# Graph stage of a four-layer graph network: decay factors by way of DRAM, and a last product on array quarters

## The chip, the cores and the metric

The kernel runs on one core of a Trainium2 chip. The metric is the device time of one execution in microseconds (us). The time before is 1333.43 us, the median of three runs (1332.13 to 1334.1).

The names of the engines in what follows: PE is TensorE (matmul), PEld its weight loads, DVE is VectorE, ACT is ScalarE, POOL is GpSimd, SP is SyncE, which here issues the DMAs of the graph stage.

## The reference

The input `x` has 32 graphs of 256 nodes with 128 features, `adj` 32 adjacency matrices of 256x256. Four layers follow one another, each with a layer norm ahead and a residual around it:

```python
x = x + _L0_gnn_ref(_layernorm(x), adj, ...)   # mean over neighbours, relu
x = x + _L0_ffn_ref(_layernorm(x), ...)        # slice attention around a two-way state-space scan
x = x + _L1_gnn_ref(_layernorm(x), adj, ...)   # graph attention
x = x + _L1_ffn_ref(_layernorm(x), ...)        # LSTM-like recurrence over the 256 nodes
```

The second layer is the one that the change is about. It pools the nodes of a graph into 64 slices, and runs over the slices as over time:

```python
dt = jax.nn.softplus(dt + dt_bias)
dA = jnp.exp(dt * -jnp.exp(A_log))                       # decay factor of each step and head
h = h * dA_t[:, :, None, None] + dBx_t                   # forward, and on the flipped sequence
ys = jnp.einsum('bhpn,bn->bhp', h, C_t)
...
yg = y * jax.nn.silu(z)                                  # gate, then rms norm
out = yg @ out_w.T                                       # 512 features
out = jnp.einsum('bhgc,bhng->bhnc', ot, sw)...           # slices back to nodes
return out @ out_w.T + out_b                             # 512 -> 128 features
```

Eight heads, 64 slices, both directions: the scan is 16 short sequences of 64 steps for each graph.

## The kernel before

Two graphs make a pair, and there are 16 pairs. `prepare` loads and folds the weights; `graphs` runs the first three layers over the pairs; `recurrence` runs the fourth over the 256 nodes of all graphs, after `graphs` is done, by way of a DRAM scratch for x.

`graphs` is a software pipeline written out by hand. Its stages belong to four phases: `gnn` (first layer), `slc` (slice attention), `hyd` (the state-space part and the way back to the nodes), `att` (third layer). In turn k of the loop the engines work on pair k of gnn, k-1 of slc, k-2 of hyd and k-3 of att (`LAG`), and a stage with a `+` in the table `ORDER` on one pair earlier still. `ORDER` sets, for each engine, the order in which the stages are issued in a turn; each engine executes in that order, and semaphores (`Signals.at`, `give`) hold it where a result is not there yet. The first and last turns are unrolled with the stages that have a pair; the turns between are a loop. All buffers but x itself exist once, so a stage also waits until the pair before has been read.

The state-space part stands in `hyd`. The partitions hold 2 graphs x 64 slices (steps s of the scan). The kernel writes each short scan as a matrix over (s, t): for each head the row s starts with the amount dt at t = s + 1 and is multiplied by the decay factor of t at each step. One `tensor_tensor_scan` on VectorE (L772) does this for 8 heads x 64 steps at once. Its two operands are

- `seed`, made on GpSimd (L1142): a constant mask of starts times dt;
- the decay factors of step t, the same in all 64 rows s of a graph. GpSimd makes `rep` (L1133), a mask that keeps the factor of row t-1 in column t, and TensorE multiplies it by a block matrix of ones (L1324), which sums over the rows and so spreads the factors to all 64 partitions. The scan reads them from a PSUM bank (bank4 backward, bank5 forward).

There is one such chain for each direction (`starts_bw`, `decay_bw`, `scan_bw`, and `_fw`). `mix` multiplies the scanned matrices by C·B (`cb`), adds both directions and the skip diagonal (L783, L788 on VectorE; L1157, L1160 on GpSimd), and `hyd.y` (L1337) multiplies by x: 16 matmuls of 64x64x64, each on one quarter of the array; the graph picks the row half and the bank, the head the column half. VectorE gates (L793), TensorE multiplies by the hydra output weight (`hyd.out`, L1354), ScalarE copies the result into `outb` (L1025).

The last product is `hyd.token_rows` (L1364): it multiplies `outb` by the final weight. `outb` is a tile of 128 x (4, 2, 128) that was zeroed once; for each head pair m and graph b it holds the 64 slices of the even head in columns 0 to 63 of partitions 0 to 63, those of the odd head in columns 64 to 127 of partitions 64 to 127, and zeros elsewhere. So a full matmul of 128x128x128 gives the rows of both heads, with half of its products zero. `hyd.add` (L1372, L808) brings the slices back to the nodes.

Dependencies that the prediction follows: `project_z` on TensorE (L1281) waits for scan_bw, since it writes the bank that held the backward factors; `hyd.y` waits for `mix`; `slc_dve.rows`, `att_dve.rows` and the rest of a turn on VectorE come behind `hyd.add`.

Of the kernel before, what the change touches and what calls it, by code (L numbers as in the profile page):

```python
# [24 lines left out]
F32 = mybir.dt.float32  # L25
# [15 lines left out]
NEG_INF = -9000000000000000.0  # L41
STEPS = 4
# [3 lines left out]
CONST_PARTS = {"ident": 128, "fold": 128, "block": 128, "prev": 64, "starts": 64, "next_rev": 64, "starts_rev": 64, "diag": 64}  # L46


def constants():
    p = np.arange(128)[:, None]  # L50
    q = np.arange(128)[None, :]
    t = np.arange(64)[None, :]
# [6 lines left out]
        "block": p // 64 == q // 64,  # L59
        "prev": s == t - 1,  # L60
        "starts": t == s + 1,
        "next_rev": s == 64 - t,
        "starts_rev": t == 64 - s,
        "diag": s == t,
# [21 lines left out]
def started(i):  # L86
# [19 lines left out]
    "hyd_pe": ["bc_dt", "x", "decay_bw", "cb_skip", "xT", "decay_fw", "z", "y", "out", "square_sum", "token_rows0",  # L106
               "token_rows1", "x_added"],
# [5 lines left out]
    "hyd_pool": ["x_bias", "starts_bw", "decay_bw", "starts_fw", "decay_fw", "skip_diag", "mix_bw", "mix_diag", "squares_half", "squares_sum", "rms"],  # L113
# [34 lines left out]
        gnn.stats att.stats att.add""",  # L148
    "tensor": """
        hyd.out+ hyd.squares+ slc.pooled1+ hyd.token_rows+ slc.states+ hyd.add+ slc.statesT+ slc.sharesT+  # L150
        hyd.project_bc slc.norm att.norm hyd.project_x slc.logits0 gnn.norm att.bilinear slc.logits1 gnn.hidden0
        att.values0 att.values1 att.logits0 att.logits1 slc.logits2 hyd.decay_bw gnn.hidden1 slc.logits3 hyd.cb
        hyd.transpose gnn.messages0 hyd.decay_fw hyd.project_z att.weights0 att.weights1 slc.pooled0
        gnn.messages1 hyd.y att.out""",
    "scalar": """
        att.elu+ slc.pooled1+ hyd.token_rows+ slc.statesT+ slc.sharesT+ hyd.conv_bc hyd.exp_dt hyd.activate_bc
        att.norm slc.norm gnn.adjacency hyd.conv_x gnn.norm att.bilinear hyd.decay slc.logits0 gnn.hidden0
        att.values0 att.values1 hyd.activate_x att.logits0 gnn.hidden1 slc.logits1 hyd.cb hyd.transpose att.exp0
        att.logits1 att.exp1 hyd.gate att.weights0 att.weights1 slc.logits2 hyd.gated slc.logits3 hyd.out
# [275 lines left out]
LAYER_NORMS = ("gnn", "slc", "att")  # L435


def graphs(nc, t_in, w, bank, X, x3_dram, first_x_loaded, x_loaded, large_loaded):

    with ExitStack() as ctx:  # L440
        def sb(name, shape, dt=F32):
# [1320 lines left out]
```

## Time and profile before

| | us |
|---|---|
| median of 3 runs | 1333.43 |
| profiled execution | 1329.19 |
| its span | 1327.4 |
| TensorE busy | 1148.1 |
| VectorE busy | 942.1 |
| ScalarE busy | 553.0 |
| GpSimd busy | 349.5 |

The profiled execution is one execution of the program; its own time is 1329.19 us, and the span, from its first to its last instruction, is 1327.4 us. Times inside it count from the start of the span. A timeline row gives the start, the length, engine, source line, operation, the output and inputs by the program's names, and in brackets how long the engine had been idle before and what ended that. Where a row has a count (x4), the length is that of the whole group of instructions. A matmul in float32 appears as two instructions. Matmuls are pipelined, and their ends are modelled, so one group's end and the next one's start overlap a little.

### The profile page before, as it was taken

Reading aid. Unit: us, or ns where it says so; the run is one execution under the profiler, and the core shown is the slowest. Engines: PE = TensorE matmul, PEld = TensorE weight load, DVE = VectorE, ACT = ScalarE, POOL = GpSimd, SP = SyncE. Lnnn points to the kernel's source line nnn. Section 1 sums busy time; section 2 is a strip of 40 time slices with the busy share of each in tenths; the row PEclk is TensorE's granted clock in tenths of the full one; section 3 lists DMA queues with packets and bytes.
Section 4 is the critical chain, followed back from the end, with each engine's and each line's share of the span. In section 5 each row is a group of like instructions: output and inputs, shape, how many; then the busy total and the mean of one; then the engine's idle time right before and its main releaser. Section 6 shows DMA issues by size and latency. Waiting matters only on the chain. (4 is left out here: it accounts for less than half of the span.)

```text
span 1327.4 us, 34832 instructions
## 1 busy us (share of the span) xinstructions
PE 1148.1 (86%) x10705; PEld 880.7 (66%) x10705; DVE 942.1 (71%) x3723; ACT 553.0 (42%) x1899; POOL 349.5 (26%) x379
## 2 busy tenths in 40 slices
PE   5589999999999999999999998478888888888886
PEld 2358778878878878877887887255555555555554
DVE  1477898898888888889889765256666666666665
ACT  0144554455455454445445444233333333333333
POOL 1134433434443443343343433000000000000000
PEclk9999999999999999999999999789999999999999
DMA  8210011001101101101100000000000000000000
GB/s 264 77 33 1 8 34 40 31 9 40 40 0 40 40 0 40 40 4 36 40 30 10 25 25 25 13 16 18 20 20 16 20 20 16 20 20 16 20 20 13
DMA packets 52503, 39.63 MB, mean 30 GB/s; under 512 B 5095, under 2 KB 49259, under 8 KB 52460
## 3 DMA queue, kind: packets, MB, share of 16 engines
q1 hardware_dynamic: 46564, 30.95, 7.7%
q10 hardware_dynamic: 5896, 8.15, 2.0%
q8 instruction: 22, 0.36, 0.1%
q14 instruction: 21, 0.17, 0.0%
HBM read 30.70 MB, written 8.39 MB: 29 GB/s over the span
## 5 line engine op out<-in xcount | busy, mean ns | idle before, releaser
L1698 PEld LDWEIGHTS bank<-h_parts,v_rec 128*128 128x128 bf16 x3840 | 129.9, 96 | 187.3 <-DVE h_parts L1571 178.0
L1698 PE MATMUL bank<-h_parts,v_rec 128*128 128x32 f16 x3840 | 164.4, 178 | 89.9 <-DVE h_parts L1571 89.9
L1680 PE MATMUL bank<-v_rec 128*128 128x384 bf16 x759 | 165.5, 327 | 0.0
L1643 POOL TENSOR_TENSOR rstd<-var,root 128x1 f32<-128x1 f32 x64 | 34.7, 542 | 412.5 <-DVE var L1538 412.5
L1281 PEld LDWEIGHTS bank<-statesT,w_in 128*128 128x128 f32 x1152 | 134.7, 193 | 8.2 <-issue 8.0
L1616 ACT ACTIVATE factor<-bank 128x32 f32<-128x32 f32 x256 | 51.7, 202 | 209.4 <-PE bank L1698 209.4
L1281 PE MATMUL bank<-statesT,w_in 128*128 128x128 f32 x1152 | 137.4, 276 | 0.0
L1565 DVE TENSOR_TENSOR_SCAN cell<-factor,addend 128x64 f32<-128x64 f32 x256 | 74.7, 292 | 86.0 <-ACT addend L1618 72.2
L1115 POOL TENSOR_TENSOR shares<-expo,ssum 128x512 f32<-128x512 f32 x64 | 70.1, 1096 | 155.9 <-DVE ssum L663 155.9
L1571 DVE TENSOR_TENSOR h_parts<-o_gate,tanh_c 128x32 f16<-128x32 f32 x256 | 49.2, 192 | 76.1 <-ACT tanh_c L1622 76.1
L1622 ACT ACTIVATE tanh_c<-cell 128x32 f32<-128x32 f32 x256 | 58.8, 230 | 79.6 <-DVE cell L1565 79.6
L1672 PE MATMUL bank<-rowsT,u_rec 128*128 128x128 f32 x384 | 91.2, 321 | 0.4 <-ACT rowsT L1610 0.4
L1680 PEld LDWEIGHTS bank<-v_rec 128*128 128x128 bf16 x759 | 69.9, 98 | 18.9 <-issue 0.3
L1244 PE MATMUL bank<-w_logits,rowsT_slc 128*128 128x512 f32 x128 | 67.4, 609 | 1.3 <-ACT rowsT_slc L912 0.7
L1253 PE MATMUL bank<-shares,rows_slc 128*128 128x512 f32 x128 | 61.7, 604 | 2.5 <-POOL shares L1115 2.5
L1372 PE MATMUL bank<-spread,sharesT 128*128 128x128 f32 x512 | 60.7, 277 | 0.8 <-ACT spread L1032 0.8
L1142 POOL TENSOR_TENSOR seed<-consts,dtv 128x512 f32<-128x512 f32 x32 | 33.4, 1044 | 105.3 <-DVE dtv L739 105.3
L1354 PE MATMUL bank<-gated,w_out 128*128 128x128 f32 x512 | 59.9, 275 | 1.0 <-DVE gated L793 1.0
L654 DVE TENSOR_REDUCE ssum<-expo 128x8 f32<-128x512 f32 x64 | 43.3, 677 | 23.9 <-ACT expo L941 23.9
L1354 PEld LDWEIGHTS bank<-gated,w_out 128*128 128x128 f32 x512 | 58.5, 192 | 1.1 <-issue 1.1
L1372 PEld LDWEIGHTS bank<-spread,sharesT 128*128 128x128 f32 x512 | 58.5, 192 | 1.0 <-ACT spread L1032 1.0
L1672 PEld LDWEIGHTS bank<-rowsT,u_rec 128*128 128x128 f32 x384 | 57.9, 191 | 0.7 <-ACT rowsT L1610 0.7
(227 smaller groups left out, 2575.6 us busy)
## 6 DMA issues: line engine op xcount, KB each, us to landing
adj_a<-in_adj SPq DMA_DIRECT2D x16, 512.0 KB, 3.8
adj_t<-in_adj SPq DMA_DIRECT2D x16, 512.0 KB, 4.5
x_scratch<-X SPq DMA_DIRECT2D x32, 128.0 KB, 1.9
x_in<-x_scratch SPq DMA_DIRECT2D x64, 64.0 KB, 1.8
out<-x_out SPq DMA_DIRECT2D x64, 64.0 KB
w_in<-in_in_wT ACTq DMA_DIRECT2D x1, 2336.0 KB, 14.0
w_out<-in_hy_out_wT ACTq DMA_DIRECT2D x1, 1024.0 KB, 12.2
consts<-in_consts SPq DMA_DIRECT2D x1, 352.0 KB
```

The source lines that it names most:

```text
L1115: Q.tensor_tensor(heads(shares[:, n, :]), heads(expo[:, n % 2, :]), broadcast(ssum[:, 1, n, :], 2, G), ALU.mult).then_inc(*s["slc_pool"].g ...
L1244: T.matmul(bank[3 - n % 2][:, :], rowsT["slc"][:, n * 128:(n + 1) * 128], w["logits"][:], start=True, stop=True).then_inc(*slc.give(f"logi ...
L1253: last = T.matmul(bank[3 - b][:, :], rows["slc"][:, 2 * b + k, :], shares[:, 2 * b + k, :], start=(k == 0), stop=(k == 1))
L1281: last = T.matmul(psum[:, (j % KT) * 128:(j % KT + 1) * 128], w["in"][:, k, j * 128:(j + 1) * 128], statesT[:, k, :], start=(k == 0), stop ...
L1354: last = T.matmul(bank[4][:, m * 128:(m + 1) * 128], w["out"][:, k, m * 128:(m + 1) * 128], gated[:, k, :], start=(k == 0), stop=(k == KT ...
L1372: last = T.matmul(bank[4][:, n * 128:(n + 1) * 128], sharesT[:, m, n * 128:(n + 1) * 128], spread[:, n // 2, m, :], start=(m == 0), stop=( ...
L1565: V.tensor_tensor_scan(out=cell[:].rearrange("p b e -> p (b e)"), data0=factor[:].rearrange("p b e -> p (b e)"), data1=addend[:].rearrange ...
L1616: S.activation(factor[:, :, 1], part[0], ACT.Sigmoid).then_inc(*rec.give(f"i{k}"))
L1622: S.activation(tanh_c[:], cell[:, :, 1], ACT.Tanh).then_inc(*rec.give(f"tanh_c{k}"))
L1672: last = T.matmul(gates[q % 2][g][:, 0:C], w["u"][:, g * F:(g + 1) * F], rowsT[:, q % 2, :], start=True, stop=False, skip_group_check=True)
L1680: T.matmul(bank[6][:, C:4 * C], w["v"][:, 0, 0:F], w["v"][:, n, :], start=True, stop=True)
L1698: last = T.matmul(gates[q % 2][g][:, k * B:(k + 1) * B], w["v"][:, share, g * F:(g + 1) * F], h_parts[:, part, :], start=False, stop=True, ...
```

## The change

The change has three parts.

1. The decay factors take another way. The rep products on GpSimd, the block products on TensorE and their masks go. TensorE transposes the 128x16 tile dt·A to 16x128 (`turn_dt`), ScalarE takes its exponential into `decay_row` (16 x 128), SP stores that in a DRAM scratch, whose line for each graph has a place for 2 directions x 8 heads x 65 numbers, and SP loads each graph's line back to 64 partitions at once by a broadcast (`dec`, 128 x 1044). The place t = 0 of each head is never stored and stays zero: the scratch is cleared once, from a zeroed `dec`, ahead of the first turn, and that zero separates one head from the next. A head is therefore 65 wide (`LINE`), and the backward direction reads the line from its end. The scans take both operands from SBUF.

2. The last product runs on quarters of the array. `outT` is a plain copy of the result of `hyd.out`, without zeros; 16 matmuls of 64x64x128 take the place of 8 of 128x128x128. For graph b = 1 the heads of a pair change places, since a quarter's output partitions then differ; the slice logits of the second graph and the `pooled` copies swap the heads of each pair to match.

3. The table `ORDER` is new on all engines. The set of stages is the same, but for the decay stages (`hyd.decay_bw` and `_fw` on TensorE and GpSimd go, `hyd.turn_dt` on TensorE, `hyd.decay_out` and `hyd.decay_in` on SP are new). `project_z` no longer waits for scan_bw.

```diff
+LINE = G + 1
+DECAY_LINE = 2 * H * LINE + 4
...
     "sync": """
-        gnn.stats att.stats att.add""",
+        gnn.stats att.stats hyd.decay_out hyd.decay_in att.add""",
...
     "gpsimd": """
-        hyd.starts_fw+ hyd.decay_fw+ slc.logits1+ hyd.diag+ slc.logits2+ hyd.mix+ slc.logits3+ hyd.square_sums+
-        slc.pooled0+ hyd.squares+ hyd.bias slc.stats att.stats gnn.stats hyd.starts_bw hyd.decay_bw""",
+        slc.stats gnn.stats att.stats hyd.bias hyd.starts_bw hyd.starts_fw slc.logits1 hyd.diag slc.logits2
+        hyd.mix slc.logits3 hyd.square_sums slc.pooled0 hyd.squares""",
...
+                def store_decay(i):
+                    if isinstance(i, int) and i == 0:
+                        sp.wait_ge(decay_cleared, 16)
+                    sp.wait_ge(*s["hyd_act"].at("decay", i))
+                    lines = decay_dram[bass.ds(i, 1), :, 0:2 * H * LINE].rearrange("o b (k t) -> k (o b) t", t=LINE)
+                    sp.dma_start(lines[:, :, 1:LINE], decay_row[:].rearrange("k (b t) -> k b t", b=2)).then_inc(decay_stored, 16)
+
+                def load_decay(i):
+                    sp.wait_ge(decay_stored, i * 16 + 16)
+                    if started(i - 1):
+                        sp.wait_ge(*s["hyd_dve"].at("scan_fw", i - 1))
+                    for b in range(2):
+                        sp.dma_start(dec[b * 64:(b + 1) * 64, :], decay_lines[bass.ds(2 * i + b, 1)].to_broadcast([64, DECAY_LINE])
+                                     ).then_inc(decay_loaded, 16)
+
+                sp.wait_ge(cleared, CLEARED)
+                sp.dma_start(decay_lines, dec[0:2 * NP, :]).then_inc(decay_cleared, 16)
...
                         dve.wait_ge(*s["hyd_pool"].at(f"starts_{way}", i))
-                        dve.wait_ge(*s["hyd_pe"].at(f"decay_{way}", i))
+                        dve.wait_ge(decay_loaded, i * 32 + 32)
+
                         line = seed[:, e].rearrange("p h t -> p (h t)")
-                        V.tensor_tensor_scan(out=line, data0=bank[5 - e][:, :], data1=line, initial=0.0, op0=ALU.mult, op1=ALU.add
+                        factors = dec[:, 2 * H * LINE:H * LINE:-1] if e else dec[:, 0:H * LINE]
+                        V.tensor_tensor_scan(out=line, data0=factors, data1=line, initial=0.0, op0=ALU.mult, op1=ALU.add
...
                 def hyd_decay(i):
-                    act.wait_ge(*s["hyd_dve"].at("dt_a", i))
-                    if started(i - 1):
-                        act.wait_ge(*s["hyd_pool"].at("decay_fw", i - 1))
-                    S.activation(DECAY, DT_A, ACT.Exp).then_inc(*hyd.give("decay"))
+                    act.wait_ge(*s["hyd_pe"].at("dt_turned", i))
+                    if started(i - 1):
+                        act.wait_ge(decay_stored, i * 16)
+                    S.activation(decay_row[:], bank[6][0:2 * H, 384:512], ACT.Exp).then_inc(*hyd.give("decay"))
...
                 def hyd_out(i):
-                    act.wait_ge(*s["hyd_pe"].at("out", i))
-                    src = bank[4][:, :].rearrange("p (m b g) -> p m b g", m=KT, b=2)
-                    for half in (0, 64):
-                        last = S.copy(outb[half:half + 64, :, :, half:half + 64], src[half:half + 64])
-                    last.then_inc(*hyd.give("out"))
+                    evacuate(outT[:].rearrange("p m b g -> p (m b g)"), bank[4][:, :], "hyd", "out", i)
...
                 Q.memset(cb[:, G + 1:G + 2], 0.0).then_inc(cleared, 1)
-                Q.memset(outb[:], 0.0).then_inc(cleared, 1)
+                Q.memset(dec[:], 0.0).then_inc(cleared, 1)
...
+                def hyd_turn_dt(i):
+                    pe.wait_ge(*s["hyd_dve"].at("dt_a", i))
+                    T.transpose(bank[6][0:2 * H, 384:512], DT_A, ident).then_inc(*hyd.give("dt_turned"))
...
                 def hyd_z(i):
-                    pe.wait_ge(*s["hyd_dve"].at("scan_bw", i))
+                    if started(i - 1):
+                        pe.wait_ge(*s["hyd_dve"].at("x", i - 1))
                     project(bank[4], range(KT)).then_inc(*hyd.give("z"))
...
                     pe.wait_ge(*s["hyd_act"].at("out", i))
                     pe.wait_ge(*s["hyd_dve"].at("mean_square", i))
-                    for b in range(2):
-                        for m in range(KT):
-                            last = T.matmul(bank[5 + b][:, m * 128:(m + 1) * 128], outb[:, m, b, :], w["fin"][:, m, :], start=True, stop=True)
-                        last.then_inc(*hyd.give(f"token_rows{b}"))
+                    pe.nop(nofuse=True)
+
+                    for m in range(KT):
+                        for b in range(2):
+                            for e in range(2):
+                                side = (e + b) % 2
+                                last = T.matmul(bank[5 + b][side * 64:(side + 1) * 64, m * 128:(m + 1) * 128],
+                                                outT[e * 64:(e + 1) * 64, m, b, :], w["fin"][e * 64:(e + 1) * 64, m, :], start=True, stop=True)
+                    last.then_inc(*hyd.give("token_rows"))
```

How the instructions stand now is shown at three places. The first is VectorE in the second half of a turn of the loop, around `hyd.add` (the row that adds bank4 to X). Before:

```order
L551 BN_STATS stats_gnn<-X 128x6
L806 REGISTER_ALU
L807 ISA
L808 ISA
L808 TENSOR_TENSOR X<-X,bank4 128x512
L557 ISA
L560 BN_AGGR moments_gnn<-stats_gnn 128x2 x4
L562 REGISTER_ALU
L565 TENSOR_SCALAR var_gnn<-moments_gnn 128x4
L812 ISA
L551 BN_STATS stats_att<-X 128x6
```

After:

```order
L581 BN_AGGR moments_gnn<-stats_gnn 128x2 x4
L583 REGISTER_ALU
L586 TENSOR_SCALAR var_gnn<-moments_gnn 128x4
L829 REGISTER_ALU
L830 ISA
L831 ISA
L831 TENSOR_TENSOR X<-X,bank4 128x512
L835 ISA
L572 BN_STATS stats_att<-X 128x6
```

The moments and variance of gnn moved from behind `hyd.add` to ahead of it; gnn's statistics, which stood just ahead of it, now stand near the start of the turn.

The second is TensorE from the last product's end of a turn on: the rows before it are the pooling of the second graph (`slc.pooled1`), those behind it `slc.states`. Before:

```order
L1345 MATMUL bank6<-ones,sq_sum 128x1 x2
L1253 MATMUL bank2<-shares,rows_slc 128x512 x2
L1364 MATMUL bank5<-w_fin,outb 128x128 x4
L1364 MATMUL bank6<-w_fin,outb 128x128 x4
L1261 MATMUL bank3<-w_states,pooled 128x65 x4
```

After:

```order
L1356 MATMUL bank6<-ones,sq_sum 128x1 x2
L1268 MATMUL bank2<-shares,rows_slc 128x512 x2
L1371 REGISTER_ALU
L1372 REGISTER_ALU
L1379 MATMUL bank5<-w_fin,outT 64x128 x2
L1379 MATMUL bank6<-w_fin,outT 64x128 x2
L1379 MATMUL bank5<-w_fin,outT 64x128 x2
L1379 MATMUL bank6<-w_fin,outT 64x128 x2
```

Its place is the same. The two row halves write one bank in a row (x2), then the other bank follows.

The third is SP in the loop. Before:

```order
L532 DMA adj_t<-in_adj 128x4x256
L535 ISA
L537 ISA [waits att_dve]
L537 DMA x3_scratch<-X 128x2x128
L537 ISA
L537 DMA x3_scratch<-X 128x2x128
```

After:

```order
L535 DMA adj_t<-in_adj 128x4x256
L546 ISA
L548 ISA [waits hyd_act]
L548 DMA decay_scratch<-decay_row 16x2x64
L551 ISA
L553 ISA [waits decay_stored]
L555 ISA [waits hyd_dve]
L555 DMA dec<-decay_scratch 64x1044
L555 ISA
L555 DMA dec<-decay_scratch 64x1044
L538 ISA
L540 ISA [waits att_dve]
```

The store and the two loads of the decay factors stand between the adjacency load and the store of x (x3), and the loads wait for the store to land.

## Rows read from the trace of the kernel before

**Rows 1.** Stretches: us; busy us (count) of PE, PEld, DVE, ACT, POOL; PEclk, DMA.
```profile
412.60:460.54 47.94, 46.32 (x349) 38.56 (x347) 40.95 (x132) 23.55 (x50) 19.45 (x19) 1.00 0.08 27
860.60:1327.40 466.80, 368.20 (x5111) 245.53 (x5111) 282.83 (x1600) 169.00 (x1089) 35.14 (x69) 0.98 0.07 18
```

**Rows 2.** Timeline, graph stage: the turns' marks and the ring's rows.
```profile
125.56 0.96 PE L1298 MATMUL bank<-w_in,statesT 128*128 128x16 f32 x8
...
408.95 0.69 DVE L808 TENSOR_TENSOR X<-X,bank 128x512 f32 x1 [0.17 <-issue]
...
440.25 0.68 DVE L788 TENSOR_TENSOR mix<-mix 128x512 f32<-128x512 f32 x1
...
441.07 0.69 PE L1337 MATMUL bank<-mix,xtok 64*64 64x64 f32 x32
...
456.88 0.69 DVE L808 TENSOR_TENSOR X<-X,bank 128x512 f32 x1 [0.17 <-issue]
...
748.07 0.96 PE L1298 MATMUL bank<-w_in,statesT 128*128 128x16 f32 x8
```

**Rows 3.** Timeline, TensorE: last product and one decay product.
```profile
401.39 1.95 PE L1364 MATMUL bank<-w_fin,outb 128*128 128x128 f32 x16
...
426.65 1.02 PE L1324 MATMUL bank<-rep,consts 128*128 128x512 f32 x2
```

**Rows 4.** Timeline, VectorE, between hyd.add and mix.
```profile
409.55 0.37 DVE L560 BATCH_NORM_AGGREGATE moments_gnn<-stats_gnn 128x2 f32<-128x6 f32 x4
...
410.14 0.87 DVE L551 BATCH_NORM_STATS2 stats_att<-X 128x6 f32 x4
...
416.99 0.28 DVE L749 SCALAR_TENSOR_TENSOR bT<-th,cx 64x128 f32<-64x128 f32 x1 [0.48 <-ACT th L988]
...
431.01 0.17 DVE L764 TENSOR_TENSOR skip<-bank,skip_D 128x8 f32<-128x8 f32 x1 [0.34 <-ACT cb L1009]
...
433.26 0.69 DVE L832 SCALAR_TENSOR_TENSOR e_t<-bank,leak 128x512 f32<-128x512 f32 x1 [0.50 <-ACT leak L1055]
```

**Rows 5.** Timeline, VectorE beside GpSimd; then L841 and L573: ns min/median/max.
```profile
435.38 1.27 POOL L1157 TENSOR_TENSOR mix<-seed,cb 128x512 f32<-128x512 f32 x1
435.75 0.93 DVE L850 TENSOR_SCALAR amax<-amax 128x2 f32<-128x2 f32 x1
...
436.59 1.21 DVE L772 TENSOR_TENSOR_SCAN seed<-bank,seed 128x512 f32<-128x512 f32 x1
...
436.73 1.27 POOL L1160 TENSOR_TENSOR mix<-mix,diag 128x512 f32<-128x512 f32 x1
...
L841 DVE CUSTOM_DVE_ANT_0 e_t<-e_t,mask x64: 412/426/1481, 140.5 to 846.8; 128x256 f32<-128x256 f32 x64
...
L573 DVE TENSOR_SCALAR rows_att<-X,moments_att,rstd_att x64: 336/342/348, 125.6 to 833.1; 128x127 f32 x44, 128x127 f32<-128x127 f32 x20
```

**Rows 6.** Timeline, VectorE: dt_a and the first scan, a middle and the last turn.
```profile
420.50 0.17 DVE L742 TENSOR_TENSOR dtv<-dtv,neg_A 128x16 f32<-128x16 f32 x1
...
429.45 1.22 DVE L772 TENSOR_TENSOR_SCAN seed<-bank,seed 128x512 f32<-128x512 f32 x1
...
799.36 0.17 DVE L742 TENSOR_TENSOR dtv<-dtv,neg_A 128x16 f32<-128x16 f32 x1
...
805.91 1.22 DVE L772 TENSOR_TENSOR_SCAN seed<-bank,seed 128x512 f32<-128x512 f32 x1
```

**Rows 7.** DMA issues: count, KB each, median us from issue to landing.
```profile
adj_a<-in_adj SPq DMA_DIRECT2D x16, 512.0 KB, 3.8
adj_t<-in_adj SPq DMA_DIRECT2D x16, 512.0 KB, 4.5
x_scratch<-X SPq DMA_DIRECT2D x32, 128.0 KB, 1.9
```

**Rows 8.** Timeline, start of the graph stage.
```profile
34.17 5.59 SPq L527 DMA_DIRECT2D adj_a<-in_adj  x2
...
34.38 0.95 POOL L1100 MEMSET outb<- 128x1024 f32 x1
```

More of the change, by code:

```diff
@@ L154 @@
[L154 removed]
+        hyd.add+ slc.statesT+ slc.sharesT+ hyd.project_bc slc.norm att.norm hyd.project_x slc.logits0
+        att.bilinear gnn.norm att.values0 hyd.turn_dt slc.logits1 att.values1 att.logits0 gnn.hidden0
+        slc.logits2 hyd.cb gnn.hidden1 slc.logits3 att.logits1 hyd.transpose att.weights0 gnn.messages0
+        hyd.project_z slc.pooled0 att.weights1 gnn.messages1 hyd.y att.out hyd.out hyd.squares slc.pooled1
+        hyd.token_rows slc.states""",
     "scalar": """
[L156 removed]
@@ L157 @@
-        att.norm slc.norm gnn.adjacency hyd.conv_x gnn.norm att.bilinear hyd.decay slc.logits0 gnn.hidden0
-        att.values0 att.values1 hyd.activate_x att.logits0 gnn.hidden1 slc.logits1 hyd.cb hyd.transpose att.exp0
-        att.logits1 att.exp1 hyd.gate att.weights0 att.weights1 slc.logits2 hyd.gated slc.logits3 hyd.out
+        hyd.gated+ att.elu+ hyd.out+ slc.pooled1+ hyd.token_rows+ slc.statesT+ slc.sharesT+ hyd.conv_bc att.norm
+        hyd.exp_dt hyd.activate_bc slc.norm gnn.adjacency hyd.conv_x att.bilinear hyd.decay att.values0 gnn.norm
@@ L160 @@
+        hyd.activate_x att.values1 slc.logits0 att.logits0 gnn.hidden0 hyd.cb gnn.hidden1 slc.logits1 att.exp0
+        att.logits1 hyd.transpose att.exp1 hyd.gate att.weights0 slc.logits2 att.weights1 slc.logits3
         slc.pooled0""",
     "vector": """
-        att.inverse+ slc.sum3+ slc.inverse3+ gnn.degree1+ att.out+ att.negative+ gnn.scale1+ hyd.squares+
-        gnn.mixed1+ gnn.add+ att.elu+ att.add+ slc.norms+ slc.states+ slc.stats slc.moments gnn.stats hyd.add+
-        gnn.moments att.stats att.moments slc.rows att.rows gnn.rows att.mask hyd.conv_bc hyd.activate_bc hyd.dt
@@ L165 @@
-        slc.max0 slc.minus_max0 hyd.conv_x slc.max1 slc.minus_max1 hyd.activate_x slc.sum0 att.leaky0
-        slc.inverse0 slc.max2 att.masked0 att.minus_max0 hyd.scan_bw hyd.skip slc.minus_max2 slc.sum1
-        gnn.degree0 att.leaky1 slc.inverse1 att.masked1 att.minus_max1 hyd.scan_fw hyd.mix_fw gnn.scale0
-        slc.max3 gnn.mixed0 hyd.gate hyd.mix slc.minus_max3 slc.sum2 hyd.gated slc.inverse2""",
+        gnn.degree1+ gnn.scale1+ gnn.mixed1+ att.out+ att.negative+ gnn.add+ hyd.squares+ gnn.stats att.elu+
@@ new lines @@
+        att.add+ slc.norms+ slc.states+ slc.stats slc.moments gnn.moments hyd.add+ att.stats att.moments
+        slc.rows att.rows gnn.rows hyd.conv_bc att.mask hyd.activate_bc hyd.dt slc.max0 hyd.conv_x
+        slc.minus_max0 slc.max1 hyd.activate_x slc.minus_max1 slc.sum0 att.leaky0 slc.inverse0 slc.max2
+        att.masked0 att.minus_max0 hyd.scan_bw slc.minus_max2 hyd.skip slc.sum1 att.leaky1 gnn.degree0
+        slc.inverse1 att.masked1 att.minus_max1 hyd.scan_fw gnn.scale0 slc.max3 gnn.mixed0 hyd.mix_fw hyd.gate
```

89 lines of the change are left out of this document (38 added, 51 removed).

## The prediction

> **What bounds the kernel now.** I read the stretches first. The recurrence, from 860.6 us to the end, takes 466.8 us, and the diff does not touch it; only the graph stage ahead of it can move [rows 1]. The bc_dt products (L1298) mark its turns: from 125.56 to 748.07 there are 13, 47.89 us each on average [rows 2]. In one of them, 47.94 us long, TensorE is busy 46.32 us, VectorE 40.95, ScalarE 23.55, GpSimd 19.45, at full clock [rows 1].
>
> TensorE looks like the bound, but the timeline shows that it is not alone. VectorE's last addition of mix (L788) starts at 440.25 and lasts 0.68, so it ends at 440.93; the product y that reads it (L1337) starts at 441.07 [rows 2]. It is just in time. From y on TensorE feeds the rest of the turn up to hyd.add on VectorE (L808) at 456.88: 15.81 us. From the hyd.add before, at 408.95, VectorE needs 31.98 us to the end of mix [rows 2]. The two halves make a ring: 31.98 + 0.14 + 15.81 = 47.93, the turn. So what TensorE saves between hyd.add and y is worth nothing unless VectorE gets faster there too; what it saves between y and hyd.add counts in full. That splits the change.
>
> **TensorE, part by part, in one steady turn.** Removed: two decay products (L1324), in which two instructions each take 1.02 [rows 3], 2.04 together. Added: one transpose of 16 columns of dt, which I bound by 0 and by one such product, 1.02, and take at 0.15. All of it lies in VectorE's half of the ring and counts zero.
>
> The last product (L1364, L1379 after) lies in the other half. Its 8 matmuls of 128 rows stream 8 x 128 columns in 1.95 [rows 3]; the new one has 16 matmuls on quarters of the array, 16 x 128 columns. Four at once would be half of 1.95, 0.98. The nearest row is y itself: 16 quarter matmuls of 64 columns, 8 x 128 in sum, in 0.69 [rows 2], so twice that for the new product, 1.38. Ends: 0.69 if issue alone counts, 3.9 one by one. I take 1.15: gain 0.8, counted in full.
>
> In y the two row halves of the array write two banks (bank4 + b); the new product sends both row halves to one bank, side by side in partitions, and no row of before shows that. The Trainium skill ("PSUM — Partial Sum Buffer", section "PSUM bank collisions raise a hardware error") quotes AWS: "different row tiles are not able to access the same PSUM bank at the same time". If that makes them take turns, pairs alone overlap: rival B below.
>
> The evacuation ahead of it becomes one copy instead of two on ScalarE; the product pooled1 stands between out and it in both orders and covers the copy: 0. The copies of pooled with another order of heads move as many elements: 0.
>
> **VectorE between hyd.add and mix.** Its work stays, its order changes. gnn's moments and var, which delay att's stats from 409.55 to 410.14, now stand ahead of hyd.add: -0.55. The wait of 0.48 for tanh at bT is filled by the mask, which moves behind conv_bc. The wait of 0.34 at skip goes, since minus_max2 stands ahead of it. The wait of 0.50 at leaky1 goes, since on ScalarE exp0 no longer stands behind cb and xtok [rows 4]. Together -1.87. The scans get 520 elements for 512: +0.02 each.
>
> Against it stands contention with GpSimd. L850, two elements wide, lasts 0.93 while GpSimd's mix (L1157) runs from 435.38 to 436.65 [rows 5]. L841, which reads two tiles of SBUF, takes 0.43 mostly and up to 1.48 [rows 5]. The scans took their factors from PSUM and ran beside L1160 at 1.21, undisturbed [rows 5]; now both their operands lie in SBUF. The Trainium skill ("SBUF — State Buffer", section "Who interferes with whom") says that a VectorE instruction with two SBUF inputs contends with a GpSimd instruction that reads SBUF; the two forms of L841 agree, and by that rule scan_fw pays up to the 1.27 of L1160. scan_fw was ready 0.14 ahead of L1160: first come it pays 0, else 1.27 [rows 5]. I take 0.4. The bias on GpSimd moves from the end of the turn to beside the layer-norm rows (L573); these were never longer than 0.348 [rows 5], but no bias stood beside them. Ends 0 and 1.05 (what L841 loses); I take 0, for they have one tile as source. Two products on GpSimd (rep) go; VectorE read PSUM beside them: 0.
>
> **The decay factors by way of DRAM.** Now dt_a (L742) starts at 420.50 and the first scan at 429.45, 8.78 after its end, with nothing waited for [rows 6]. The new path: transpose, exp, store, two loads. dt_a ends 0.77 earlier by the gains ahead of it (not 1.03, as tanh itself takes 0.25 more), 419.9. TensorE has four other groups ahead of the transpose; I bound its delay by 0 and 1.5 and take 1.0; with transpose and exp of some 0.6 the factors stand at 421.5, and SP issues at 421.7. The store (8 KB) is bound by the 1.9 of 128 KB below and the 4.5 of the slower adjacency load above, as it has short pieces; I take 1.9. The loads are 2 x 261 KB; 512 KB land in 3.8 or 4.5 [rows 7], and I take 4.2, and 0.7 for SP's wake-up and second issue: 428.5. The scan is reached at 419.9 + 8.78 = 428.7. Slack 0.2, as good as none. Ends: 3.8 for the loads, no stall; 9.0, one after the other, a stall of 4.6. I take 0.3. Behind the waits on SP stand only the x3 store, due 20 us later, and the next turn's adjacency loads behind it: 0.
>
> Sum of a turn: VectorE's half -1.87 + 0.04 + 0.4 + 0.3 = -1.13; TensorE's half -0.8; ring 47.93 - 1.93 = 46.0. TensorE's busy time would be 46.32 - 2.04 - 0.8 + 0.15 = 43.6, under that: it waits at y for what VectorE does not save. VectorE's 41 us stay under it too.
>
> **The whole.** 13 x 1.93 = 25.1. Edges: the turn from 748 has the same ring, -1.7. The last turn with hyd work has less cover: 799.36 to 805.91, 6.4 after dt_a's end [rows 6], where the trip needs 7.7 without the delay on TensorE: +1.3; its last product stands exposed, -0.8, and the copy ahead of it, half of two, -0.5: 0.0. The first such turn (84 to 125) lacks the same cover: +1.3 and -1.5, -0.2. Start: SP issued the first adjacency load at 34.17; now it waits for GpSimd's memset, 34.38 to 35.33 [rows 8], and issues a clearing store of 131 KB ahead: 1.2 + 0.5 of issue, and 0.3 of shared queues: +2.0. Edges +0.1, total -25.0.
>
> The profiled execution took 1329.19, its span of 1327.4 and 1.8 around it: 1304.2 after. The median of the runs, 1333.43, lies 4.24 above it: 1308.4; I say 1308.
>
> **Rivals.**
> A. The DRAM trip is late. For: slack 0.2. Against: transfers of that size land in time. If the loads go one after the other it is 4.6 late and the ring is 47.93 - 1.87 + 0.04 + 0.4 - 0.8 + 4.6 = 50.3: 13 x 2.4 and 9 at the edges, 1373. It turns slower from 2.2 late. Chance 0.05. Milder, 1.3 late, the ring is 47.0: 1321; 0.15.
> B. Quarters of one bank take turns: the product stays at 1.95, ring 46.8: 1319; 0.15. At the end of 3.9 it is 1344; 0.02.
> C. Contention eats VectorE's gain: scan_fw 1.27, rows 1.05, and no stall for DRAM as that is then covered; ring 47.93 - 1.87 + 0.04 + 2.32 - 0.8 = 47.6: 1329, seen in full at 0.03; half of it, 1318, 0.1.
> D. All goes well: no stall, no contention, product 0.98: ring 45.1, 1297; 0.13.
> The forecast, 1308, has 0.37.
>
> **How the numbers follow.** The likeliest case alone is 1302 to 1314. D below, B, half of C and mild A above are within 8 in 10: 1297 to 1323. A measurement of this kernel can tell 0.2%, 2.7 us, from no change. Faster: forecast, D, B's first, C, mild A: 0.91. Slower: the ends of A and B, 0.07. Same: 0.02, out of C and mild A where they meet the old time.
>
> **What would show it.** Turns of 46.0 between bc_dt products; the last product at 1.15 (B if 1.95); under 0.5 of idle before scan_bw, ended by a DMA (A if 1.5 or more); scan_fw at 1.24 (C if over 2); no wait left at bT, skip and leaky1; TensorE waiting for mix before y; ScalarE's first cast 2 us later. The prediction is wrong where a turn is over 47, or where the ring closes over another wait than these.

## The result and the profile after

| | before | after |
|---|---|---|
| median of 4 runs, us | 1332.78 | 1312.96 (1311.84 to 1315.37) |
| ratio | | 0.9854, 95% interval 0.9836 to 0.9873 |
| profiled execution, us | 1329.19 | 1315.37 |
| its span, us | 1327.4 | 1313.6 |

The kernel became 1.46% faster: 19.8 us by the medians. Run a second time beside other kernels (`changed_again`, below) it took 1314.0, ratio 0.9876, interval 0.9861 to 0.9891. The forecast was 1308, with a range of 1297 to 1323.

The two profiled executions lie only 13.8 us apart: that of before is the shortest of all executions of before, that of after the longest of its four. So I read the profiles stretch by stretch, and take the profile of `changed_again` (span 1310.4) as a second witness for the edges.

Two stretches of after answer to [rows 1], with the same columns: a steady turn, and the recurrence.

```profile
406.45:452.61 46.16, 44.19 (x362) 36.87 (x360) 41.15 (x131) 23.04 (x49) 17.92 (x17) 1.00 0.14 40
848.50:1313.60 465.10, 368.69 (x5111) 245.56 (x5111) 283.19 (x1597) 169.02 (x1089) 34.34 (x64) 0.98 0.06 18
```

The turn is 46.16 us for 47.94; TensorE has 2.1 us less to do and VectorE no less. The recurrence does the same work as before.

The timeline of after has the marks of the turns and the rows of the ring, as in [rows 2]; L831 is hyd.add, L811 mix, L1348 y, L1379 the last product, L1313 the bc_dt product.

```profile
129.59 0.96 PE L1313 MATMUL bank<-w_in,statesT 128*128 128x16 f32 x8
...
402.80 0.69 DVE L831 TENSOR_TENSOR X<-X,bank 128x512 f32 x1 [0.41 <-PE bank L1388]
...
432.87 0.68 DVE L811 TENSOR_TENSOR mix<-mix 128x512 f32<-128x512 f32 x1
...
433.70 0.69 PE L1348 MATMUL bank<-mix,xtok 64*64 64x64 f32 x32 [0.73 <-DVE mix L811]
...
442.05 1.10 PE L1379 MATMUL bank<-w_fin,outT 64*64 64x128 f32 x32
443.08 2.00 PE L1276 MATMUL bank<-w_states,pooled 128*128 128x65 f32 x16
...
448.95 0.69 DVE L831 TENSOR_TENSOR X<-X,bank 128x512 f32 x1 [0.40 <-PE bank L1388]
...
729.47 0.96 PE L1313 MATMUL bank<-w_in,statesT 128*128 128x16 f32 x8
```

VectorE's half, from hyd.add to the end of mix, is 433.55 - 402.80 = 30.75 us (31.98 before), then 0.15, and TensorE's half, from y to hyd.add, 15.25 (15.81 before). They sum to 46.15. TensorE now waits 0.73 us for mix ahead of y, where before it showed no wait.

The 13 turns between the same marks took 599.88 us for 622.51. All stretches, by the profiles; "again" is `changed_again`:

| stretch | forecast | after | again |
|---|---|---|---|
| start to the first bc_dt product | +2.0 | 84.55 to 88.28, +3.73 | 86.58, +2.03 |
| first turn with hyd work | -0.2 | 41.01 to 41.31, +0.30 | 42.18, +1.17 |
| 13 turns | -25.1 | 622.51 to 599.88, -22.63 | 599.47, -23.04 |
| next turn | -1.7 | 44.94 to 44.47, -0.47 | 46.09, +1.15 |
| from the last such product to the end of X | 0.0 | 64.79 to 68.78, +3.99 | 65.90, +1.11 |
| from there to the end | 0 | 469.60 to 470.88, +1.28 | 470.18, +0.58 |
| sum | -25.0 | -13.8 | -17.0 |

The turns carry out 90% of what was forecast for them. The larger part of what is missing sits at the edges. These sums compare the shortest execution of before with the longest of after; by the medians the kernel lies 4.6 us above the 1308.4 of the forecast, not 11.

### The profile page after: what moved, and what is told of

Read it like the earlier page. It is cut to its first block and busy times, and to the rows that moved or that the text cites. A ratio compares the mean times of both kernels' runs of the same rounds, so it can differ in the third digit from the quotient of the medians.

```text
span 1313.6 us, 35326 instructions
## 1 busy us (share of the span) xinstructions
PE 1118.2 (85%) x10913; PEld 858.7 (65%) x10913; DVE 948.7 (72%) x3723; ACT 545.2 (42%) x1883; POOL 327.3 (25%) x347
## 5 line engine op out<-in xcount | busy, mean ns | idle before, releaser
L1296 PE MATMUL bank<-statesT,w_in 128*128 128x128 f32 x1152 | 137.2, 276 | 0.0
L1296 PEld LDWEIGHTS bank<-statesT,w_in 128*128 128x128 f32 x1152 | 133.4, 193 | 0.0
L1157 POOL TENSOR_TENSOR seed<-consts,dtv 128x520 f32<-128x520 f32 x32 | 33.2, 1059 | 105.8 <-DVE dtv L760 98.8
L1083 ACT ACTIVATE e_t<-e_t,amax 128x256 f32<-128x256 f32 x64 | 31.8, 499 | 64.3 <-DVE amax L873 64.3
```

What stands on the lines that cost most here:

```text
L1296: last = T.matmul(psum[:, (j % KT) * 128:(j % KT + 1) * 128], w["in"][:, k, j * 128:(j + 1) * 128], statesT[:, k, :], start=(k == 0), stop ...
```

## The experiments

Eleven variants ran, and the changed kernel once more. All times are device us; "ratio" is to the kernel before, run on the same chip beside them.

### What each part is worth

Each of the three parts alone, and order and quarters together. In `order_only` the two decay products stand in the new order ahead of `hyd.cb` and `hyd.project_z`, and GpSimd's rep behind each seed:

```diff
-        slc.logits2 hyd.cb gnn.hidden1 slc.logits3 att.logits1 hyd.transpose att.weights0 gnn.messages0
-        hyd.project_z slc.pooled0 att.weights1 ...
+        slc.logits2 hyd.decay_bw hyd.cb gnn.hidden1 slc.logits3 att.logits1 hyd.transpose att.weights0 gnn.messages0
+        hyd.decay_fw hyd.project_z slc.pooled0 att.weights1 ...
```

> The kernel before with the new order alone; decay factors and last product as before. Theory 1, two strands between hyd.add and y, the longer one counts: VectorE's is now 30.76 us (after) against 31.98 (before), but TensorE's, 30.9 less its wait of 0.73 for mix, gets the two decay products back (1.82 from start to start, less 0.11 for the transpose) and is 31.9; with 15.8 from y to hyd.add the turn is 47.7 us, the kernel about 1329. Theory 2, VectorE alone sets that stretch, as the prediction had it: 30.8 + 0.1 + 15.8 = 46.7 a turn, 1317.

In `dram_only`, in the old order, with the transpose behind `slc.logits1`:

```diff
-        ... hyd.project_x slc.logits0 gnn.norm att.bilinear slc.logits1 gnn.hidden0
+        ... hyd.project_x slc.logits0 gnn.norm att.bilinear slc.logits1 hyd.turn_dt gnn.hidden0
```

> The kernel before with the decay factors by transpose, DRAM and loads alone. Theory 1 and 2 alike: VectorE's stretch of 31.98 us is untouched, the turn stays 47.9, and start and the first and last turn lose 1.9 and twice 0.8: about 1336. Rival, TensorE's work is the bound: its 1.7 us less per turn come back in full, 46.2 a turn and 1313. Rival, the loads are late in the steady turn: over 0.5 us of wait for DMA before scan_bw, and the turn longer than 47.9 by that.

`quarters_only` has outT, the 16 quarter products and the heads turned round for the second graph, and nothing else of the change:

> The kernel before with the last product on four array quarters alone. All theories of the ring: the product takes 1.1 us for 1.95, 0.3 of it is lost again to the start of the product and to the wait for spread, so the turn is 47.4 us and the kernel about 1324. Rival, the 0.3 is not due to the product: turn 47.1, 1320.

> The changed kernel with the decay products and GpSimd's rep put back in place of the DRAM path. Theory 1: TensorE's strand of 31.9 us counts, with 15.25 from y to hyd.add: turn 47.1, about 1319, so the DRAM path is worth 0.95 a turn beside the new order although it is worth nothing alone. Theory 2: VectorE's strand counts, turn 46.1 to 46.2 as in the changed kernel, and 1310 as the start is earlier.

| kernel | time | ratio, interval | turn |
|---|---|---|---|
| before | 1332.07 | | 47.93 |
| order_only | 1325.87 | 0.9953, 0.9936 to 0.9969 | 47.39 |
| quarters_only | 1323.43 | 0.9942, 0.9925 to 0.9958 | 47.38 |
| order_and_quarters | 1318.48 | 0.9900, 0.9884 to 0.9917 | 46.84 |
| dram_only | 1344.81 | 1.0100, 1.0084 to 1.0117 | 48.17 |
| changed_again | 1314.00 | 0.9876, 0.9861 to 0.9891 | 46.15 |

Order and quarters add up: 0.54 and 0.55 a turn alone, 1.09 together. The DRAM path does not: alone it costs 0.24 a turn and 1.0% of the time, beside the other two it brings 0.69 a turn. The timeline of `order_and_quarters` shows why; first TensorE, then VectorE (L1322 are the decay products, L1337 is y, L832 leaky1, L594 degree0, L808 hyd.add, L788 mix):

```profile
420.33 1.02 PE L1322 MATMUL bank<-rep,consts 128*128 128x512 f32 x2
...
427.14 1.02 PE L1322 MATMUL bank<-rep,consts 128*128 128x512 f32 x2
...
433.72 1.06 PE L1225 MATMUL bank<-hid,adj_f 128*128 128x129 f32 x8
434.71 0.69 PE L1337 MATMUL bank<-mix,xtok 64*64 64x64 f32 x32
...
403.12 0.69 DVE L808 TENSOR_TENSOR X<-X,bank 128x512 f32 x1 [0.41 <-PE bank L1377]
...
426.21 0.69 DVE L832 SCALAR_TENSOR_TENSOR e_t<-bank,leak 128x512 f32<-128x512 f32 x1 [0.46 <-ACT leak L1053]
427.34 0.16 DVE L594 TENSOR_SCALAR deg<-bank 128x2 f32<-128x2 f32 x1 [0.44 <-PE bank L1225]
...
433.84 0.68 DVE L788 TENSOR_TENSOR mix<-mix 128x512 f32<-128x512 f32 x1
```

Before y stands no wait now: L1225 runs up to it, and mix ends only 0.19 ahead of y (434.52), so both are late together. From hyd.add to y it is 434.71 - 403.12 = 31.59 us, and with 15.25 behind it the turn of 46.84. VectorE waits 0.46 for ScalarE and 0.44 for TensorE's messages (in after, nothing at leaky1 and 0.19 at degree0). ScalarE is late since TensorE gives it cb and the second hid behind the first decay product: it copies hid 20.48 us after hyd.add, for 19.73 in after. There are two strands between hyd.add and y, and each holds up the other. Theory 2, VectorE alone, is out: it said 46.1 to 46.2 here and 46.7 for `order_only`, which took 47.39. Theory 1 has the order of things right (the DRAM path is worth nothing without the new order, and most of what is missing with it), but said 47.1 and 47.7: it added the products to a TensorE strand whose waits for rows and shares do not all stay. Its sizes are 0.3 too high in both.

`dram_only` was to cost 4 us by the theories and cost 12.7. Its profile is 15.0 longer than that of before: 2.8 before the first bc_dt product, 3.2 in the first turn with hyd work (1.7 of that a wait for the DMA at scan_bw), 4.5 over the 13 turns (0.24 in a steady one, 1.0 in two of them), 0.4 in the turn behind, 2.9 from the last bc_dt product to the end of X and 1.2 in the recurrence. In the 13 turns there was one wait for the loads, of 0.21; GpSimd and VectorE there, of `dram_only` (L1178 adds the diagonal to mix, L795 is scan_fw, L806 mix_fw):

```profile
444.02 1.23 DVE L795 TENSOR_TENSOR_SCAN seed<-dec,seed 128x520 f32<-128x520 f32 x1
444.16 2.16 POOL L1178 TENSOR_TENSOR mix<-mix,diag 128x512 f32<-128x512 f32 x1
445.29 1.59 DVE L806 TENSOR_TENSOR mix<-seed,cb 128x512 f32<-128x512 f32 x1
```

and in `order_and_quarters`, where the scan reads its factors from PSUM:

```profile
430.35 1.21 DVE L772 TENSOR_TENSOR_SCAN seed<-bank,seed 128x512 f32<-128x512 f32 x1
430.48 1.27 POOL L1157 TENSOR_TENSOR mix<-mix,diag 128x512 f32<-128x512 f32 x1
```

The scan with both operands in SBUF does contend with GpSimd, but it started 0.14 ahead and GpSimd paid: 2.16 us for 1.27. In the old order mix_fw comes straight behind it, while GpSimd still works, and takes 1.59 instead of the 0.68 it takes in the changed kernel, where four short instructions stand between them and GpSimd, which takes 2.16 there too, has just ended. So the price of the SBUF operand was there, and the new order of `mix_fw` avoids paying it on VectorE in a steady turn. That agrees with the Trainium skill ("SBUF — State Buffer", section "Who interferes with whom"), by which a VectorE instruction with two SBUF inputs contends with a GpSimd instruction that reads SBUF. Here the loser is GpSimd.

### Are four quarters what makes the product short?

```diff
-                                side = (e + b) % 2
+                                side = e
```

and the heads of the second graph not turned round.

> The changed kernel with the last product on the two diagonal quarters of the array alone (each head's 64 rows to the 64 columns of the same side, for both graphs; the heads are not turned round). Theory, four quarters at once make the gain: the product takes 1.95 us again instead of 1.10 and the turn 47.0, about 1324. Rival, the gain is due to the smaller instructions whatever quarter they are in: 1.1 and 1313. Rival, rows of both halves in one bank at once cost time in the changed kernel: here, where each pair shares a bank too, nothing would tell it apart but a product over 1.95.

Measured: 1328.61, ratio 0.9977 (0.9967 to 0.9986), turn 47.02 as the theory said; the time is 4.6 us above its 1324. Of the 14.6 us more than `changed_again`, 11 lie in the 13 turns by the profiles, the rest ahead of them and behind. The timeline of `diagonal_quarters`, TensorE:

```profile
445.61 1.96 PE L1268 MATMUL bank<-shares,rows_slc 128*128 128x512 f32 x4
447.50 1.96 PE L1379 MATMUL bank<-w_fin,outT 64*64 64x128 f32 x32
449.39 2.00 PE L1276 MATMUL bank<-w_states,pooled 128*128 128x65 f32 x16
451.23 3.79 PE L1388 MATMUL bank<-spread,sharesT 128*128 128x128 f32 x32
```

The product is back at 1.96: with two quarters in use it is no faster than the 8 full products with zeros in them, and turning the heads round for one graph is what brings the gain. The same rows settle where 0.2 us of it went. The product ahead lasts 1.89 from start to start and the one behind 1.84; in the kernel before it was 1.80 and 1.73. These 0.1 each are there in `quarters_only` too (1.89 and 1.84), with fast and slow product alike: they belong to the place where quarters stand between products on the whole array, not to a wait for spread, as I had expected for the second. For the 0.1 ahead one rival is left: all three kernels also have a nop (`pe.nop`) in front of the quarter product, and no run takes it out alone. Behind the product there is none.

### The bias beside the layer-norm rows

```diff
-        slc.stats gnn.stats att.stats hyd.bias hyd.starts_bw hyd.starts_fw slc.logits1 hyd.diag slc.logits2
-        hyd.mix slc.logits3 hyd.square_sums slc.pooled0 hyd.squares""",
+        slc.stats gnn.stats att.stats hyd.starts_bw hyd.starts_fw slc.logits1 hyd.diag slc.logits2
+        hyd.mix slc.logits3 hyd.square_sums slc.pooled0 hyd.squares hyd.bias""",
```

> The changed kernel with GpSimd's bias back at the end of its turn. Theory: rows_att takes 1.96 us instead of 1.11 because its first instruction (1.195 instead of 0.34) runs into the bias; beside fin and X behind y that same loss falls into VectorE's wait of 2.2 us for the norms. Turn 45.3 us instead of 46.16, 13 times 0.85 and some at the edges: about 1301. Rival: rows_att is long for another reason, or the loss moves into the stretch from y to hyd.add: turn 46.1, 1313.

The rows of after that gave the theory, timeline and then the durations of the four instructions of the line in that turn (ns min/median/max):

```profile
406.35 1.26 POOL L1147 TENSOR_TENSOR X<-X,out_b 128x512 f32 x1
406.50 1.96 DVE L594 TENSOR_SCALAR rows_att<-X,moments_att,rstd_att 128x127 f32 x4 [0.23 <-POOL rstd_att L1128]
...
L594 DVE TENSOR_SCALAR rows_att<-X,moments_att,rstd_att x4: 332/334/1195, 406.5 to 408.1; 128x127 f32 x4
```

And of `bias_last`:

```profile
400.58 1.11 DVE L594 TENSOR_SCALAR rows_att<-X,moments_att,rstd_att 128x127 f32 x4 [0.23 <-POOL rstd_att L1128]
...
434.77 1.66 POOL L1147 TENSOR_TENSOR X<-X,out_b 128x512 f32 x1
435.44 1.54 DVE L900 SCALAR_TENSOR_TENSOR X<-fin,X 128x512 f32 x1
438.34 0.23 DVE L692 TENSOR_SCALAR norms<-bank 128x4 f32<-128x4 f32 x2 [1.37 <-PE bank L1276]
```

rows_att is back at 1.11. The bias collides with another instruction now, X (L900), which takes 1.54 instead of 0.69, but VectorE waits behind it anyway: 1.37 us for the norms instead of 2.21. The bias itself takes 1.66 there for 1.26; it had started behind an instruction of VectorE (L895, at 434.63). The turn is 45.31 as expected, the time 1303.76, ratio 0.9799 (0.9783 to 0.9815): 9 to 10 us under the changed kernel by the medians, 12 expected. The 13 turns give 11.0 of them by the profiles; the turn behind them, with a granted clock of 0.96, takes 45.38 for 44.47.

### How near was the DRAM trip to being late?

```diff
                     sp.wait_ge(decay_stored, i * 16 + 16)
                     if started(i - 1):
+                        sp.wait_ge(*s["att_act"].at("leak0", i - 1))
+                    if started(i - 1):
                         sp.wait_ge(*s["hyd_dve"].at("scan_fw", i - 1))
```

> The changed kernel with the decay loads held back until ScalarE's leak0 is done, from 418.16 to about 419.4 us in the turn from 406.45, 1.25 later. Theory: the factors land some 0.3 us ahead of scan_bw in the steady turn, so VectorE waits 0.9 to 1.0 for a DMA there and the turn is 47.1 us, the kernel about 1325. Rival, the trip has a slack of over 1.2 us: turn 46.15, 1313. Rival, the wait falls into another one on VectorE (leaky1, degree0) and is partly given back: turn 46.5 to 47.

Measured: 1331.90, ratio 1.0008 (0.9998 to 1.0017), turn 47.27 in the middle. The timeline of `loads_late`, SP's issue and VectorE's scan_bw (L797):

```profile
471.57 1.18 SPq L557 DMA_DIRECT2D dec<-decay_scratch x2
...
476.36 1.24 DVE L797 TENSOR_TENSOR_SCAN seed<-dec,seed 128x520 f32<-128x520 f32 x1 [1.47 <-DMA dec<-decay_scratch]
```

In after the loads leave 3.93 us after dt_a starts, here 5.38: 1.45 later, and VectorE waits 1.22 to 1.64 for them in the 13 turns, 1.47 here. So in a steady turn the trip has at most some 0.2 us to spare. Being 1.4 us late is enough to give back the whole gain: the 13 turns take 613.6 us for 599.9, and the stretch behind the last bc_dt product 72.4 us for 65.9 to 68.8, with a wait of 3.09 for the loads in it. The theory had the turn (47.1) and 1325 for the time, 7 us too low: it had nothing for the last turns.

### The edges

The clearing store behind the first adjacency load:

```diff
                     sp.dma_start(adj_a[:], adj_rows[:, bass.ds(i * TP, TP), :]).then_inc(adj_a_loaded, 16)
+                    if isinstance(i, int) and i == 0:
+                        sp.wait_ge(cleared, CLEARED)
+                        sp.dma_start(decay_lines, dec[0:2 * NP, :]).then_inc(decay_cleared, 16)
...
-                sp.wait_ge(cleared, CLEARED)
-                sp.dma_start(decay_lines, dec[0:2 * NP, :]).then_inc(decay_cleared, 16)
```

> The changed kernel with the clearing store of the decay scratch issued behind the first adjacency load. Theory: the first cast of ScalarE comes 1.9 us earlier against the first layer-norm rows, and the whole kernel with it: about 1311. Rival, the start was longer by the loads of the weights alone: no change, 1313.

ScalarE's first cast starts at 41.06 in after and at 39.22 in `clear_late`, and its last bc_dt product at 771.50 for 773.94. Yet the time was 1313.88, ratio 0.9882 (0.9865 to 0.9898), no better than the changed kernel's. The 2.4 us of the profile are 0.18% and lie within both intervals: the runs show no gain and exclude none of that size. The first cast alone differs by 0.6 us between two executions of the changed kernel (41.06 and 40.48).

TensorE's clock in the last turns, with idle products in its waits (`fill` is called at seven places):

```diff
+                def fill(i, n):
+                    if isinstance(i, int) and i == NP - 1:
+                        pe.wait_ge(*s["slc_act"].at("sharesT3", i))
+                        for _ in range(n):
+                            T.matmul(bank[3][:, :], w["ident"], w["in"][:, 0, 0:512], start=True, stop=True)
```

> The changed kernel with idle products (512 columns, 0.86 us each, into a bank nobody reads) in front of TensorE's waits in the last turn with hyd work and in the last attention stage: 1, 2, 1, 5, 3, 3 and 4 of them. Theory, the granted clock falls because TensorE waits so long there: the last product att.out of the turn goes back from 3.63 us to 2.05, the product with spread from 5.29 to 3.84, bilinear, values and att.out of the last stage get shorter by some 3: 5 to 7 us less, 1306 to 1308. Rival, the clock falls on its own accord or by the other engines: no gain, or a loss where a filler is late, 1313 to 1316.

> The changed kernel as it is, run beside the others: 1313 by all theories, turn 46.15; it shows how far the start and the last turns differ from one execution to the next (last stretch 68.8 us if the lower clock there is no accident).

The stretches of after, of `changed_again` and of `fill_tail` that hold the last turn with hyd work, and the last attention stage of after and of `fill_tail` (columns as in [rows 1]; the granted clock is the third number from the end):

```profile
786.00:814.00 28.00, 23.32 (x205) 21.97 (x204) 13.79 (x30) 8.41 (x19) 6.76 (x6) 0.82 0.15 40
814.00:843.00 29.00, 13.77 (x46) 9.99 (x46) 9.82 (x35) 7.29 (x17) 1.01 (x1) 0.75 0.00 1
```

```profile
786.00:814.00 28.00, 19.14 (x208) 17.76 (x208) 15.62 (x39) 8.50 (x20) 7.58 (x7) 1.00 0.15 43
```

```profile
786.00:814.00 28.00, 24.89 (x222) 20.23 (x223) 15.63 (x40) 8.51 (x20) 7.50 (x7) 1.00 0.15 44
814.00:835.00 21.00, 18.72 (x69) 9.93 (x67) 7.77 (x25) 7.29 (x17) 0.43 (x1) 1.00 0.01 1
```

In after the clock is partly at the lower of its two levels (1.2 for 2.4 GHz) in that turn, and two products show it on the timeline: att.out behind y and the product with spread.

```profile
797.13 0.70 PE L1348 MATMUL bank<-mix,xtok 64*64 64x64 f32 x32 [1.61 <-DVE mix L811]
797.76 3.63 PE L1439 MATMUL bank<-vals,attT 128*128 128x128 f32 x16
...
808.27 5.29 PE L1388 MATMUL bank<-spread,sharesT 128*128 128x128 f32 x32 [1.44 <-ACT spread L1053]
```

The same two in `changed_again`:

```profile
798.12 2.05 PE L1439 MATMUL bank<-vals,attT 128*128 128x128 f32 x16
...
807.05 3.84 PE L1388 MATMUL bank<-spread,sharesT 128*128 128x128 f32 x32 [1.44 <-ACT spread L1053]
```

With nearly the same waits ahead of them they ran at full clock there; instead the fall came a turn earlier, in att.out at 754.48 behind a wait of 2.38 us for mix (3.68 us), and made that turn 46.09 instead of 44.47. In after the same wait of 2.38 stands in that turn, and no fall follows. Nor did the change bring such falls into the turns with hyd work: in before the clock fell in the same turn (0.96 from 748.07 to 793.01), in a decay product and `project_z`. And in the last turn of after it had fallen ahead of att.out already, in the logits of att (L1419) and `project_z` (L1296), which take 1.03 and 3.74 at full clock. First before, then after:

```profile
764.74 1.92 PE L1324 MATMUL bank<-rep,consts 128*128 128x512 f32 x2 [0.67 <-ACT xtok L912]
766.45 4.64 PE L1281 MATMUL bank<-statesT,w_in 128*128 128x128 f32 x32
```

```profile
786.88 1.51 PE L1419 MATMUL bank<-rowsT_att,bil 128*128 128x256 f32 x4
...
789.89 4.20 PE L1296 MATMUL bank<-statesT,w_in 128*128 128x128 f32 x32
```

So the fall follows no single wait, and its place differs from one execution to the next. With the waits filled the clock stays at 1.00 from 786 to 835, the stretch from the last bc_dt product to the end of X takes 61.0 us for 65.9 to 68.8, and the kernel 1306.79, ratio 0.9817 (0.9801 to 0.9834): 6 to 7 us less, as the theory said. Most of that is not a loss that the change had brought. The 4.9 us that `fill_tail` gains in this stretch on `changed_again` all lie behind the last hyd.add (24.3 us for 29.3), and there before took 29.0, at the lower clock as well.

### A faster version

> Bias at the end and the idle products in TensorE's waits together. Both theories: the turn is 45.3 us and the stretch from the last bc_dt product to the end of X 61 to 62 us; the gains add up, 1297.

> The same with the clearing store behind the first adjacency load. If the 2.4 us that its profile alone showed (the last bc_dt product at 771.50 for 773.94) are real, 1295 and 0.18% under the one before; if the start is hidden, no difference.

`bias_and_fill` took 1293.56, ratio 0.9723 (0.9709 to 0.9736), turn 45.31, last stretch 62.0 us; `bias_fill_clear` 1292.98, ratio 0.9718 (0.9704 to 0.9731). That is 20 to 21 us under the changed kernel, more than the two gains by themselves (15 to 17), and 3 us under the 1297 expected; where these 3 us come from is not shown. The late clearing store again moved the profile (last bc_dt product at 760.02 for 762.91) and hardly the runs (0.6 us, inside both intervals). Whether it is worth something stays open.

## Why the prediction was right, and where it was not

**The ring.** It holds: 30.75 + 0.15 + 15.25 = 46.15 against the forecast of 46.0. What TensorE saved behind y counted, and y waits for mix.

**"All of it lies in VectorE's half of the ring and counts zero."** For TensorE's removed products this step failed as a statement on worth. I had let VectorE's half shrink by 1.1 us and asked only whether TensorE's total busy time stayed under the turn (43.6 of 46.0). The busy time of a turn was the wrong test: between hyd.add and y alone TensorE has next to nothing to give, and `order_and_quarters` shows that without the DRAM path 0.69 of the 1.23 us is lost. Since all parts came together, the error did not show in the time.

**VectorE's terms.** From hyd.add to att's stats I took -0.55 and it was -0.40 (0.79 for 1.19 us). The wait at bT went as forecast, -0.57 for -0.48; skip, leaky1 and the rest up to mix gave -0.91 for -0.84, though a new wait of 0.19 came in at degree0; pairs of dependent instructions set apart between dt_a and scan_bw gave 0.20 that I had not counted. The rows cost +0.85, where I had taken 0 with 1.05 as the other end: my ground, one tile as source, was wrong, for rows_att is such an instruction and its first one took 1195 ns for some 340. The rows of before spoke against it already: L850, a `tensor_scalar` with one tile as source, took 0.93 us beside GpSimd's L1157 [rows 5], and 0.17 where GpSimd had nothing to do (before, below). I had read its price and not its form. I had weighed one rule of the Trainium skill's page "SBUF — State Buffer", and another one in the same section ("Who interferes with whom") speaks against me: `tensor_scalar` can enter a two-port mode, and in it contends with GpSimd. The two rows agree in the loss; whether the mode is its cause no run here shows.

```profile
429.28 0.17 DVE L850 TENSOR_SCALAR amax<-amax 128x2 f32<-128x2 f32 x1
```

Contention at the scans, 0.4 taken, was 0, for the reason given (first come); it fell on GpSimd. So of rival C the part at the rows came true and the part at the scans did not. No stall for the DRAM trip came in a steady turn, where I had taken 0.3. Sum: -1.23, forecast -1.13. Errors of both signs covered one another, and that the turn came out within 0.15 us is luck as far as these terms go.

**TensorE's half.** The product was 1.10 us (1.15 forecast), so rival B, the halves taking turns in a bank, is out. But 0.2 us went to its borders, for which the sum had no term: -0.56 for -0.8.

**The DRAM trip.** Transposed 1.29 us after dt_a's end (1.0 taken), stored in 1.4 (1.9), loaded in 3.9 (4.2): no stall in a steady turn, with at most some 0.2 to spare, where I had 0.2. Two of the 13 turns do show a wait for it (0.45 at 146.13 and 0.95 at 238.65 us), and so do the first turn with hyd work and the last, 0.84 and 0.80 us, less than the 1.3 I had taken. Rival A did not come, but `loads_late` shows how close it was.

**The edges.** This is where the forecast missed. The start was right: the first cast came 2.7 us later (38.32 to 41.06), and 0.85 of that stood there already when GpSimd's memsets began (35.03 for 34.18), which the change does not touch. The turn behind the 13 and the stretch after it were not: I gave them the ring of the steady turn and an even balance.

In the turn behind the 13 the ring's gain on VectorE did not come. From hyd.add to the end of mix it took 29.17 us for 29.15. There is no gnn work left there whose moments could be moved (0.55 of the forecast), rows_att took 2.05 for 1.11, and mix_fw, with only one instruction left between it and the scan, 1.11 for 0.69. In after:

```profile
729.18 2.05 DVE L594 TENSOR_SCALAR rows_att<-X,moments_att,rstd_att 128x127 f32<-128x127 f32 x4
...
752.53 1.11 DVE L806 TENSOR_TENSOR mix<-seed,cb 128x512 f32<-128x512 f32 x1
```

TensorE's half gave its 0.55, and that is the -0.47 of the table; the clock was full in this turn in after. In `changed_again` it fell there and took 1.6 us more.

In the last turn it took 23.2 us from the bc_dt product to y in both executions, 1.6 more than before (21.6): 0.80 of it is the wait for the loads and 0.9 is rows_att again, for which I had 1.3 (my own terms for the trip, 7.6 and 6.4, give 1.2) and 0. From y to hyd.add `changed_again` was 0.8 shorter than before, and after, at the lower clock, 2.3 longer: 3.0 in att.out and the product with spread. What comes behind took 29.0 us before and 29.1 and 29.3 after, with att.out of the last attention stage at 3.62 to 3.79 each time, so the lower clock there is nothing new. Forecast -1.7 and 0.0, measured -0.5 and +4.0, or +1.2 and +1.1 again; of this the contention and the trip repeat in both executions and the clock moves. What makes the recurrence 0.6 to 1.3 us longer I do not know; it is 470.0 to 470.9 us in nearly every variant, against 469.6.

By the profile of after, a quarter of the missing 11 us lies in the turns (2.5), a sixth at the start (1.7) and the rest in the first turn with hyd work, the last turns and the recurrence.

## What to carry over

Where two engines run between the same two points, cost each change on both strands: parts of a change can be worth nothing or less alone and 0.7 us a turn together. Before giving GpSimd work a place, look at what VectorE does beside it, one-source `tensor_scalar` too, and put it where VectorE waits. Work the first and last turns out by themselves: what hides a cost in a steady turn may be missing there. Where TensorE waits often, in the last turns here, look at its granted clock in more than one execution before you put a loss down to the change.

## What the runs showed of the hardware that I had not expected

- The same program fell to the lower clock in one turn in one execution and in another turn in the next, with waits of 1.6 and 2.4 us for mix in both: 1.6 us in one product (3.63 to 3.68 for 2.05), 2.9 us over the last stretch (68.78 for 65.90).
- Quarter products between whole-array products cost 0.1 us at each border (1.89 for 1.80, 1.84 for 1.73), whatever quarters they use; ahead of them a nop may have a share in it.
- In these two pairs VectorE and GpSimd do not share the loss: the one that started later takes it all, 2.16 for 1.27 us on GpSimd behind the scan (which stays at 1.23), 1195 for 340 ns on VectorE behind the bias (which stays at 1.26).
